# Cross-attention and per-feature FFN on one core: the counted loop of four engines written out as straight steps

**Trace summary.** The page is one execution under the profiler, slowest core; times in us unless marked ns, Lnnn a source line. Parts: engine busy times, 40 slices in busy tenths (PEclk is TensorE's granted clock), DMA queues, the critical chain, the costliest instruction groups (busy, mean ns, idle before and its releaser), DMA issues.

```text
span 887.4 us, 18549 instructions
## 1 busy us (share of the span) xinstructions
PE 754.0 (85%) x6482; PEld 352.4 (40%) x6482; DVE 625.8 (71%) x1134; ACT 516.5 (58%) x833; POOL 619.6 (70%) x627
## 2 busy tenths in 40 slices
PE   6777869798989897999989897989899998978555
PEld 4433425353535343443535352444444443524121
DVE  2236568787878787787878787778888787787422
ACT  2425444749483848557484947576675748474513
POOL 6115487969696978678796968779697979585720
PEclk9888969999989999898989898999999998999878
DMA  8613564786759493966768594958487766463511
GB/s 333 159 37 83 83 119 84 141 183 116 183 107 208 99 210 83 174 138 156 143 125 187 122 188 85 193 120 197 101 176 147 167 132 131 74 141 73 142 45 75
DMA packets 329695, 121.14 MB, mean 137 GB/s; under 512 B 317296, under 2 KB 317960, under 8 KB 329596
## 3 DMA queue, kind: packets, MB, share of 16 engines
q1 hardware_dynamic: 329019, 119.22, 63.3%
q10 hardware_dynamic: 576, 0.64, 0.2%
HBM read 22.77 MB, written 16.78 MB: 45 GB/s over the span
## 4 chain that ended last, share of the span: by engine, by line
PE 51%; DVE 12%; ACT 11%; POOL 10%; issue 10%; DMA 4%; SPq 1%; ACTq 1%; POOLq 0%; DVEq 0%
PE mm_banks L1629 12%; PE tr_banks L1629 11%; PE mm_banks L1733 5%; PE mm_banks L1687 5%; PE lg_banks L1668 5%; PE mm_banks L1743 3%; PE lg_banks L1661 3%; POOL xr L716 3%; ACT x_normed L919 3%; PE tr_banks L1724 3%; POOL h_space L706 2%; ACT inner L988 2%; DVE xr L1348 2%; DVE stats L1351 2%; ACT x_parts L929 2%
## 5 line engine op out<-in xcount | busy, mean ns | idle before, releaser
L739 POOL TENSOR_TENSOR p_parts<-probs,p_parts 128x616 f16<-128x616 f32 x128 | 172.0, 1357 | 37.1 <-ACT p_parts L968 37.0
L1629 PE MATMUL tr_banks<-xT,wqT 128*128 128x512 f16 x768 | 183.5, 391 | 12.4 <-DMA xT<-x_parts 9.8
L1629 PE MATMUL mm_banks<-woT,aT 128*128 128x512 f16 x768 | 171.1, 379 | 8.6 <-issue 6.1
L733 POOL TENSOR_TENSOR probs<-probs,row_inv 128x616 f32<-128x616 f32 x128 | 154.6, 1217 | 5.0
L960 ACT ACTIVATE probs<-probs 128x616 f32<-128x616 f32 x128 | 91.1, 713 | 64.4 <-DVE probs L1319 64.2
L1319 DVE TENSOR_TENSOR probs<-lg_banks,row_max 128x616 f32<-128x616 f32 x128 | 102.4, 800 | 34.7 <-POOL p_parts L739 22.9
L1315 DVE TENSOR_REDUCE row_max<-lg_banks 128x8 f32<-128x616 f32 x128 | 100.0, 781 | 33.7 <-PE lg_banks L1668 33.7
L1629 PEld LDWEIGHTS tr_banks<-xT,wqT 128*128 128x128 f16 x768 | 74.0, 100 | 115.5 <-issue 36.4
L940 ACT ACTIVATE h_space<-xr,shift,rstd 128x512 f32<-128x512 f32 x64 | 49.1, 809 | 118.0 <-POOL shift L696 118.0
L1629 PEld LDWEIGHTS mm_banks<-woT,aT 128*128 128x128 f16 x768 | 72.9, 98 | 101.3 <-issue 16.0
L1329 DVE TENSOR_REDUCE row_sum<-probs 128x8 f32<-128x616 f32 x128 | 98.0, 786 | 19.1 <-ACT probs L960 12.7
(11 more groups left out here) (92 smaller groups left out, 965.4 us busy)
## 6 DMA issues: line engine op xcount, KB each, us to landing
xr<-in_x SPq DMA_DIRECT2D x32, 512.0 KB, 5.2
out_x<-xr SPq DMA_DIRECT2D x32, 512.0 KB, 3.1
v_now<-v_blocks SPq DMA_DIRECT2D x6, 384.0 KB, 5.5
pT<-p_parts SPq DMA_TRANSPOSE x128, 3.7
k_blocks<-kT_all SPq DMA_DIRECT2D x64, 19.2 KB, 2.9
pT<-in_L_xattn_Wk SPq DMA_DIRECT2D x1, 1024.0 KB, 8.8
wq_raw<-in_L_xattn_Wq SPq DMA_DIRECT2D x1, 1024.0 KB, 12.7
qT<-in_L_xattn_Wv SPq DMA_DIRECT2D x1, 1024.0 KB, 14.9
```

What stands on the lines that cost most here:

```text
L733: pool.tensor_tensor(block_of(k), block_of(k), inv, ALU.mult).then_inc(probs_ready, 1)
L739: pool.tensor_tensor(p_parts[:, k % PS, 1, 0:2 * LW], probs[:, k % 4, :], p_parts[:, k % PS, 0, 0:2 * LW], ALU.subtract).then_inc(p_lowere ...
L1629: last = pe.matmul(bank, stationary(a, c), moving(b, c), start=(n == 0), stop=(n == len(passes) - 1))
```

**Timings so far.**

- time, median of 3 runs (lowest to highest): 889.73 us (889.22 to 893.21)
- the profiled execution's own time: 889.21 us
- its span, first to last instruction: 887.4 us
- mean granted TensorE clock, as a share of 2.4 GHz: 0.926
- busy PE, DVE, ACT, POOL: 754.0, 625.8, 516.5, 619.6 us
- chain that ended last: PE 51%, DVE 12%, ACT 11%, POOL 10%, "issue" 10%
- a step in the steady part, not counting those in which the loop goes round: 46.92 to 47.71 us
- the two steps in which the loop goes round: 52.35 and 50.70 us
- instruction fetch, queues q8 and q14: 57 and 43 packets, 0.93 and 0.34 MB

**Computes.**

```python
def xattn(q_src, k_src, v_src, mask, Wq, Wk, Wv, Wo):
    q = q_src @ Wq.T
    k = k_src @ Wk.T
    v = v_src @ Wv.T
    q, k, v = (split_heads(q), split_heads(k), split_heads(v))
    logits = jnp.einsum('bhqd,bhkd->bhqk', q, k) / np.sqrt(D_K)
    logits = jnp.where(mask == 0, jnp.float32(-1000000000.0), logits)
    probs = jax.nn.softmax(logits, axis=-1)
    a = jnp.einsum('bhqk,bhkd->bhqd', probs, v)
    a = a.transpose(0, 2, 1, 3).reshape(q_src.shape[0], -1, D_MODEL)
    return a @ Wo.T

def ffn(x, Win, bin_, W1, b1, W2, b2, Wout, bout):
    s = jnp.einsum('btd,dm->btm', x, Win) + bin_
    h = jax.nn.relu(s[..., None] * W1 + b1)
    g = jnp.einsum('btmh,mh->btm', h, W2) + b2
    return jnp.einsum('btm,md->btd', g, Wout) + bout

x = x + xattn(layernorm(x), ctx, ctx, mask, Wq, Wk, Wv, Wo)
x = x + ffn(layernorm(x), Win, bin_, W1, b1, W2, b2, Wout, bout)
```

**Modification.** The counted loop is taken out of `run`. Steps 2 to 13 are made like step 1: each from its own number, so that every wait is on a constant. The instructions that do work, and their orders on every engine, are the same.

```diff
             for i in range(-2, 1):
                 fill_step(Step(0, i))
-            for i in range(1, FIRST_FULL):
+            for i in range(1, FIRST_FULL + LOOPED):
                 loop_step(Step(0, i))
-            with eng.Fori(0, LOOPED // 4, 1) as t:
-                for v in range(FIRST_FULL, FIRST_FULL + 4):
-                    loop_step(Step(t, v))
             for i in range(FIRST_FULL + LOOPED, GROUPS + 2):
                 drain_step(Step(0, i))
```

**Effect.** New time over old: 0.9859, so faster.

The straight kernel takes 876.8 us (median of 4 runs, 874.5 to 880.3), against 891.0 us for the kernel before in the same comparison: a ratio of 0.9859, 95% interval 0.9831 to 0.9886. By this ratio it is 12.6 us less (the two medians lie 14.2 us apart). The profiled execution took 880.34 us, the longest of its four, and is set here beside a looped one of 889.21 us, the shortest of its own. Their spans are 878.5 and 887.4 us, so this pair shows less of a gain than the medians do.

A forecast was written before the change was run, and what follows sets the result against it. The prediction took no single engine as full, with the chain of waits going from engine to engine, so stops of all engines count. Its sum was 889.7 - 8.4 - 1.6 = 879.7 us, range 873 to 885.

The forecast's parts named there:

- First term: At the two steps where the loop goes round (52.35 and 50.70 us): straight code removes the pauses, gaining 8.4 us.
- Second term: Register instructions ahead of waits on the counter: 0.2 us a step, 2.4 us over 12 steps, 1.6 us counted.
- The way to the other side: Straight code shows one 3.0 us fetch in each of the 12 steps: 917 us; slower by over 0.5% got 0.02.
- The milder way: In all steps, a granted clock of 0.93 instead of 0.96 costs up to 0.7 us each, leaving some 885 us.

The follow-up runs named there:

- second comparison: The unchanged straight kernel measured again against the looped kernel, beside the kernel with the loop on the other three engines: 879.6 us against 887.5 us, ratio 0.9902.

**Why the prediction was right, and where its sum was loose.**

**The cause: the jump back, which stops the engines until their code is there.** The gain comes from two places, the two steps in which the loop went round. They took 52.35 and 50.70 us in the looped kernel, where TensorE, VectorE and ScalarE stood for 3.0, 2.4 and 1.7 us at the first jump with no semaphore to wait for, and take 46.76 us each in the straight one. That is 9.5 us, more than the whole difference of 8.9 us between the two profiled spans. With constants in all waits and only two jumps put back the kernel took 885.6 us, 0.9959 of the looped one, and these steps were 50.00 and 50.53 us. With register waits but without jumps it took 879.9 us, 0.9903, as fast as the straight kernel in its second comparison (879.6 us, 0.9902). With loop, registers and jumps all kept, but with one instruction at the head of each round that announces the jump to the instruction fetch, the steps fell to 46.98 and 47.17 us and the kernel took 882.8 us. This last one shows that the pause is fetch, since the kernel differs from the looped one in nothing else. The Trainium skill, page "Runtime: NRT & Kernel Launch", section "Instruction fetch mechanics", says the same: "A taken branch whose target isn't in the current 2-page window forces a DMA fetch of the target page before execution can continue". The runs here agree that a taken branch stalls until its code is there, with pauses of 1.0 to 3.7 us by engine; the window of two pages was not tried. Its next words, that this is a reason to prefer full unrolling, fit too: 8.7 and 12.6 us were gained.

**First term, the pauses: predicted 8.4 us, and 9.5 us in the two traces.** The mechanism, an engine that waits for its instructions after a jump, was right. The size was low because the step put in their place was a mean of 47.3 us; the steps that came were 46.76 us long. The prediction named the pause of TensorE alone (3.0 us), but took the price from the whole step, and that was the safer way. One reading in it was wrong: that the busy times of these two steps are those of others and all the extra is idle. Of the 5.59 us that the step of the first jump lost, 4.1 us are idle time of TensorE (its two waits for "issue" were 3.0 and 1.2 us), and 1.5 us are that its work of this step took 44.61 us at a mean granted clock of 0.90 instead of 43.11 us at 0.96 (the clock has two levels, 1.2 and 2.4 GHz, and a mean of 0.90 is a fifth of the time at the lower). At the second jump it was 2.7 us idle and 1.2 us slower work. That the pause is the reason for the clock of these steps isn't shown. Ordinary steps of the looped kernel had 0.93 too; a mean of 0.90 was seen among the steps cut here only in steps with a jump, three times.

**Second term, register instructions: predicted 1.6 us, visible in the steps, not resolved in the total.** Waits on the loop's counter need register instructions ahead of them, and the prediction took their price from one stretch of a straight and a looped step, 16.96 against 17.16 us; it called that loose itself, as the straight one, step 1, has no FFN output. A cleaner comparison is the shortest of steps 2 to 13 in each kernel. It is 46.73 and 46.75 us in the two traces of the straight kernel, 46.74 with the loop on TensorE alone and 46.74 with the jumps alone; with register waits on the other three engines it is 46.85 to 47.04 us in four kernels. That is 0.1 to 0.3 us a step, and if every step paid it, 1.2 to 3.6 us over 12 steps; the 1.6 us lie in this. In the two profiled executions themselves the ten steps from 2 to 13 without a jump differ by only 0.6 us in all. One can see the cost start: in a step of the looped kernel a row of DVE's sequencer (DVEq) stands ahead of qT, on the line of the wait whose value is made from the counter,

```profile
283.71 0.70 DVE xr L1348
284.42 0.02 issue
284.44 0.70 DVE stats L1351
285.14 0.03 issue
285.17 0.04 DVEq L1303
285.21 0.04 issue
```

and qT begins 1.54 us after xr (at 285.25); in the straight kernel the row DVEq is gone and qT begins 1.45 us after it:

```profile
189.61 0.70 DVE xr L1345
190.31 0.02 issue
190.33 0.70 DVE stats L1348
191.04 0.02 issue
191.06 0.69 DVE qT L1301
```

In the total it drowns in noise: the profiled straight execution had steps 2 to 12 of 46.75 to 48.17 us, and two comparisons of the same kernel gave 12.6 and 8.7 us of gain.

**The way to the other side: straight code that must wait for its own fetch.** With one fetch of 3.0 us showing in each of the 12 steps the time would have been 917 us. A slower kernel was given 2 in 100, since the steps inside a round ran as straight code without a pause. That was right: twelve steps in a row ran without a wait of TensorE for "issue" of over 0.2 us, and the instruction queues moved 0.84 and 0.25 MB instead of 0.93 and 0.34 MB.

**The milder way, all steps at a mean clock of 0.93 instead of 0.96, did not come either.** Of the 13 steps that were cut in the profiled execution 4 had a clock of 0.93 and the others 0.96 or more, against 6 with 0.93 and one with 0.90 in the trace of before. Over whole executions the clock was 0.931 to 0.940 for the straight kernel and 0.918 to 0.935 for the looped one.

**The sum** of 879.7 us stands 2.9 us from the first median (876.8) and 0.1 us from the second (879.6), inside the range of 873 to 885. That it comes so near is in part luck. It is a gain of 10.0 us taken from 889.7 us; by the ratios the gain was 12.6 and 8.7 us, and in the second comparison the looped kernel itself took 887.5 us. In the two traces the jump steps gave 1.1 us more than their term and the other steps less than theirs (0.6 us in ten steps against 1.6), and the two errors nearly cancel. The profiled pair shows 8.9 of the 12.6 us of the first comparison; the other three straight executions took 874.5 to 878.6 us at a clock of 0.935 to 0.940, and what else they saved no trace shows.

**What to carry to other kernels.**

Look for the place in the trace where a counted loop goes round: a step that is some us longer than its neighbours, most of it idle, with waits for "issue" on several engines at once, is a jump that waits for its code, and its price is the step's excess over an ordinary one, not one engine's wait. It is paid once per jump: here two jumps among engines that hand work to each other all the time cost 9.5 us, 1% of the time. The cure is straight code, or an announced jump where straight code is too long: announced, the looped kernel took 882.8 us against 888.8 us in the same comparison, but the step in which the loop was left took 1.8 us more. What a jump costs with shorter rounds, or with one engine as the limit, was not tried. Register waits cost 0.1 to 0.3 us a step here, against 3.9 and 5.6 us for each jump, and TensorE's own showed nothing.

**What the runs showed of the hardware that was not expected.**

- A jump forward over four steps of code that never run costs nearly as much as the jump back of a loop: the two steps took 50.00 and 50.53 us, with a pause of 2.6 us on TensorE, against 52.35 and 50.70 us in the loop.
- One announcing instruction for each round hides the fetch almost wholly (TensorE's longest wait for "issue" falls from 3.0 to 0.7 us), but the step in which the loop was left took 50.95 us instead of 49.15.
- The costs of engines that jump together overlap: with the loop on TensorE alone the two jump steps were 8.6 us longer, with it on VectorE, ScalarE and GpSimd 5.0 us, with it on all four 9.5 us. No pause of GpSimd's own shows.
- Straight code caused less instruction traffic than the loop: 81 packets instead of 100 on the two instruction queues.
